# One core, four chained layers: first mixes gathered per tile, block searches spread over the tiles, cache gathers issued set by set

## The chip, the cores and the metric

The kernel runs on one core of one Trainium2 chip. The time is the device time of that core in microseconds (us), lower is better. A core has TensorE (PE; its weight loads are PEld), VectorE (DVE), ScalarE (ACT), GpSimd (POOL) and the sync queue (SP). Each has its own instruction stream and they meet only through semaphores. Transfers are issued by SP, ACT or POOL and carried by 16 DMA engines. On-chip memory is SBUF, 128 partitions wide; TensorE writes to PSUM (`banks`).

## The reference

`x` is (128, 32, 256) float32. Four layers are each added to `x`:

```
x = x + einsum('bct,bcd->bdt', x, w0[itok_B_1_198])          # layer 0, 200 mixes of 32x32
x = x + attention(x, tables=itok_Bx257, kv_lens=itok_B_37)    # layer 1
x = x + einsum('bct,bcd->bdt', x, w2[itok_B_0_7])             # layer 2, 8 mixes
x = x + einsum('bct,bcd->bdt', x, w3[itok_B_0_7]) + bias[itok_B_0_7]   # layer 3

# attention: 8 query heads, 4 key heads of 32, 32 new tokens per item
q, k, v = x @ Wq.T, x @ Wk.T, x @ Wv.T ; q, k = rope(rms(q)), rope(rms(k)), pos = kv_lens + t
k_blocks[table[pos // 16], :, pos % 16] = k ; v_blocks likewise    # blocks of 16 tokens
scores over the last 128 positions, softmax, times v, times Wo
```

The block ids in the tables are drawn at random, so items can share blocks, and the last writer of a block row wins.

## The kernel before

Four batch items of 32 channels fill 128 partitions and make a tile; there are NT = 32 tiles. After a set-up there are two stages.

**Set-up.** GpSimd gathers one row of `w0` per item (4 KB) into `xmix` (line 319); the sync queue stores it to DRAM (`d_w[0]`, line 277) and loads it back in tile layout as `wc` (line 279). A gather of table rows (line 323) gives each item's 11 block ids (`blk`), and two gathers of whole 16 KB blocks (`items`, line 331) copy the blocks that the new tokens fall in. The sync queue stores them to the DRAM tensor `fresh` (line 285), and one direct transfer on ACT's queue writes zeros to it (line 639). VectorE finds for each item which other items write the same blocks: a comparison (`below`, `later`), counts by TensorE, and then eleven searches over 384 numbers (line 488), which yield the rows for the new tokens (`toki`) and for the windows (`widx`: old rows in the cache, new rows in `fresh`).

**Stage A, projection,** is a software pipeline over slots `s`; each engine's `a_slot(s)` does its step for tile s minus a fixed lag. GpSimd spreads the 32x32 mixes of tile s + 1 to a block-diagonal 128x128 (`expand`, lines 335 to 338; SBUF to SBUF); TensorE applies it (line 796), transposes (801, 802), projects to q, k, v (811) and transposes q (821): 12 matmul rows in the profile for a tile. ScalarE copies, squares, takes the root, and computes 18 of 32 masks before the tiles and 14 in them. VectorE normalises and rotates (lines 551 to 585). GpSimd scatters the 128 new key and value rows of tile s - 7 to `fresh` (line 373); the first scatter waits for all block stores (`s_items` 48). At tile 5's scatter (k == 5) GpSimd also waits for `s_w23d`, the store of the combined mixes of layers 2 and 3 (line 281), before it gathers them.

**Stage B, attention,** works on windows: NW = 64, two per tile, each with the rows of two items, 88 partitions of 4 KB, in a ring of RING = 8 slots. A window is filled twice: `old_rows(w)` gathers from the cache (line 344), `new_rows(w)` gathers from `fresh` over it (line 351) and waits for the old rows to have landed; rows out of bounds are skipped. The slot is free again when TensorE has transposed the window's keys (`s_kt`) and the sync queue's four value moves (line 300, SBUF to SBUF) have landed. Per step j (half a tile, one head group) TensorE does scores(j + 2), keys(j + 4) and the transposes of the probabilities (859); per tile also values (875), the spreading of reciprocals (884), the projection (891) and the mix of layers 2 and 3 (897). VectorE adds masks and takes maxima (597), and copies probabilities from PSUM (628). ScalarE does the exponentials (722). The order of GpSimd and of the sync queue in this stage is:

```
for n in range(NT):                      # GpSimd, w = RING + 2 n
    new_rows(w - 2), new_rows(w - 1); old_rows(w), old_rows(w + 1); expand(...)
for W in range(NW + 4):                  # sync queue
    values(W)                            # waits for window W and for s_pv, W - VRING + 1
    if W % 2 == 1: n = (W - 5) // 2; wait x4 of n; store output n
```

`x4`, the finished tile, has two buffers.

Of the kernel before, what the change touches and what calls it, by code (L numbers as in the profile page):

```python
# [10 lines left out]
ALU = mybir.AluOpType  # L11
# [32 lines left out]
VRING = 4  # L44
SRING = 3
KRING = 8

# [33 lines left out]
def build(nc, x, choices, spread_choices, tables, bias, w0, w2, w2t, w3, wqkv, wo, q_scale, k_scale,  # L81
# [3 lines left out]
    with ctx:  # L85
# [59 lines left out]
        cov = pcut(NI * BLOCK // 2).bitcast(BF16)  # L145
        p_tok = pcut(T)
# [26 lines left out]
        zeros = cut(ROW)  # L173
# [24 lines left out]
        ft_i = smalli[:, 64:64 + NT]  # L198
        st_i = smalli[:, 96:96 + NT]
# [20 lines left out]
        s_x = [sem(f"x_loaded{k}") for k in range(3)]  # L220
# [9 lines left out]
        s_pairs, s_cnt, s_cnt2 = sem("item_pairs"), sem("last_counts"), sem("later_counts")  # L230
        s_tokm, s_biasm, s_pwin, s_spread = sem("token_rows_ready"), sem("biases_ready"), sem("window_rows_ready"), sem("indices_spread")
        s_tidx, s_bnd = sem("indices_ready"), sem("mask_bounds_ready")
# [37 lines left out]
        def _(sp):  # L270
            sp.dma_start(smalli[:, 0:3], choices).then_inc(s_cho, 16)
            sp.dma_start(kvt_i, spread_choices).then_inc(s_spc, 16)
            for k, w in enumerate((w2, w2t, w3)):
                sp.dma_start(wsubj[:, k], w.rearrange("s c d -> c s d")).then_inc(s_wsubj, 16)
            sp.dma_start(xall[:, 0:NT // 4, :], xv[:, 0:NT // 4, :]).then_inc(s_x[0], 16)
# [7 lines left out]
            for k in range(2):  # L283
                sp.wait_ge(s_itemg[k], 16)
                sp.dma_start(newv[2 * k], items[:, k]).then_inc(s_items, 16)
            sp.dma_start(xall[:, NT // 4:NT // 2, :], xv[:, NT // 4:NT // 2, :]).then_inc(s_x[1], 16)
            sp.dma_start(xall[:, NT // 2:NT, :], xv[:, NT // 2:NT, :]).then_inc(s_x[2], 16)
# [26 lines left out]
        def _(pool):  # L314
            pool.memset(zeros, 0.0).then_inc(s_zero, 1)
            pool.memset(ones_f, 1.0)
            pool.memset(ones, 1.0).then_inc(s_ones, 1)
            pool.wait_ge(s_cho, 16)
            pool.indirect_dma_start(out=xmix[:, :], out_offset=None, in_=w0.rearrange("n c d -> n (c d)"),
# [75 lines left out]
            for s in range(1, NT + 7):  # L395
                a_slot(s)
# [565 lines left out]
```

## Time and profile before

| | |
|---|---|
| Time, 3 runs | 450.39 us median, 448.71 to 457.47 |
| Profiled execution | 449.91 us, span 448.1 us |
| PE | 365.5 us busy (82%), 6026 instructions |
| DVE | 285.8 us (64%) |
| ACT | 248.1 us (55%) |
| POOL | 208.7 us (47%) |
| DMA moved | 63.44 MB, mean 142 GB/s |

The span is one execution. A busy PE is not a PE at its full clock: the profile gives the granted clock of a stretch as a share of 2.4 GHz, and in a slice at 0.5 it is at 1.2 GHz. Stage A lies between about 34 and 137 us, stage B after it. The idle time of an engine that is not the bottleneck costs nothing; what counts is which wait ends last.

### The profile page before, as it was taken

The page shows a single profiled execution, that of the slowest core. Times are in us where ns is not written, and L with a number is a line of the kernel's source. Part 1 is how long each engine was busy: PE and PEld are TensorE (multiplying, and loading weights), DVE is VectorE, ACT ScalarE, POOL GpSimd, SP SyncE. Part 2 cuts the span into 40 slices and gives each one's busy share as a digit, 9 for nine tenths or more (in the row PEclk, how much of TensorE's full clock was granted, in tenths as well). Part 3 has the DMA queues.
Part 4 walks back from the last instruction along what each step waited for, and adds up shares of the span by engine and source line. Part 5 has one row for each costly group of instructions (what it writes and reads, how often), then busy time and mean ns, then how long its engine had stood idle before and what let it go on. Part 6 is the DMA issues. An engine that isn't in the chain of part 4 may idle for free.

```text
span 448.1 us, 15974 instructions
## 1 busy us (share of the span) xinstructions
PE 365.5 (82%) x6026; PEld 244.9 (55%) x6026; DVE 285.8 (64%) x1021; ACT 248.1 (55%) x912; POOL 208.7 (47%) x239
## 2 busy tenths in 40 slices
PE   1409799999979698889887979679869897889885
PEld 0205466666644375666565656456647675656663
DVE  4880999889992275647474656655664573755772
ACT  3854477776652564744464745665563744655561
POOL 3204556458735544445355454644554455544200
PEclk9999999999999798989698989998996996988997
DMA  7999715112211855655756646675565655665430
GB/s 233 413 346 357 236 39 158 41 37 77 79 59 55 175 119 135 146 134 124 125 135 142 156 113 135 155 156 135 131 145 141 141 131 125 142 150 137 101 80 26
DMA packets 71068, 63.44 MB, mean 142 GB/s; under 512 B 28283, under 2 KB 63147, under 8 KB 70480
## 3 DMA queue, kind: packets, MB, share of 16 engines
q0 software_dynamic: 20608, 31.64, 27.4%
q1 hardware_dynamic: 47600, 27.43, 24.1%
q10 hardware_dynamic: 2784, 3.35, 2.3%
q8 instruction: 49, 0.80, 0.8%
q14 instruction: 27, 0.22, 0.2%
HBM read 58.02 MB, written 15.76 MB: 165 GB/s over the span
## 4 chain that ended last, share of the span: by engine, by line
DMA 36%; PE 15%; issue 11%; POOL 5%; DVE 1%; POOLq 0%; ACT 0%; DVEq 0%
DMA win<-cache,widx 27%; DMA win<-fresh,widx 9%; POOL win L351 4%; PE banks L859 4%; PE banks L891 3%; PE banks L875 3%; PE banks L840 2%; PE banks L850 2%; PE banks L884 1%; DVE work L628 1%; POOL win L344 1%; DMA fresh<-work,toki 1%; PE banks L897 0%; POOLq L351 0%; POOLq L344 0%
## 5 line engine op out<-in xcount | busy, mean ns | idle before, releaser
L351 POOL DMA_INDIRECT win<-fresh,widx x64 | 67.6, 1056 | 116.1 <-DMA win<-cache,widx 101.5
L722 ACT ACTIVATE work<-work 128x176 f32<-128x176 f32 x256 | 109.4, 431 | 0.7 <-DVE work L597 0.6
L628 DVE COPY work<-banks 96x1024 f32<-96x1024 f32 x64 | 78.1, 1221 | 37.7 <-PE banks L859 37.1
L714 ACT COPY work<-banks 128x352 f32<-128x352 f32 x64 | 28.7, 449 | 115.4 <-PE banks L840 115.2
L597 DVE CUSTOM_DVE_ANT_0 work<-banks,masks 128x176 f32<-128x176 f32 x256 | 71.4, 334 | 15.6 <-PE banks L850 15.0
L344 POOL DMA_INDIRECT win<-cache,widx x64 | 67.2, 1049 | 26.1 <-issue 21.0
L859 PE MATMUL banks<-cst,work 128*96 128x128 f32 x512 | 78.3, 303 | 0.0
L859 PEld LDWEIGHTS banks<-cst,work 128*96 128x96 f32 x512 | 61.7, 139 | 4.6 <-issue 1.4
L840 PE MATMUL banks<-cst,win 88*128 88x88 f32 x256 | 33.4, 255 | 37.7 <-DMA win<-fresh,widx 37.1
L811 PE MATMUL banks<-wqkv_sb,work 128*128 128x512 f32 x128 | 60.8, 598 | 0.0
L840 PEld LDWEIGHTS banks<-cst,win 88*128 88x128 f32 x256 | 23.8, 147 | 56.1 <-issue 54.5
L722 ACT ACTIVATION_READ_ACCUMULATOR work<-work 128x1 f32 x256 | 48.5, 189 | 0.0
L618 DVE TENSOR_TENSOR work<-banks,work 128x256 f32<-128x256 f32 x32 | 13.6, 425 | 54.3 <-issue 48.6
L875 PE MATMUL banks<-work 96*32 96x64 f32 x2048 | 40.4, 234 | 6.4 <-issue 4.1
L373 POOL DMA_INDIRECT fresh<-work,toki x32 | 34.2, 1069 | 19.5 <-DVE work L585 11.7
L850 PE MATMUL banks<-work,qt 32*32 32x176 f32 x2048 | 41.4, 356 | 1.9 <-ACT work L714 1.1
L891 PE MATMUL banks<-wo_sb,work 128*128 128x256 f32 x128 | 41.1, 448 | 0.7 <-DVE work L618 0.7
L875 PEld LDWEIGHTS banks<-work 96*32 96x32 f32 x2048 | 34.0, 118 | 11.6 <-issue 5.4
L796 PE MATMUL banks<-xall,work 128*128 128x256 f32 x64 | 20.6, 409 | 15.4 <-POOL work L336 15.4
L891 PEld LDWEIGHTS banks<-wo_sb,work 128*128 128x128 f32 x128 | 25.2, 219 | 14.3 <-issue 11.8
L811 PEld LDWEIGHTS banks<-wqkv_sb,work 128*128 128x128 f32 x128 | 22.2, 194 | 15.6 <-issue 15.6
L742 ACT ACTIVATE work<-banks,biast 128x256 f32<-128x256 f32 x32 | 15.2, 475 | 24.6 <-PE banks L897 24.6
(136 smaller groups left out, 507.7 us busy)
## 6 DMA issues: line engine op xcount, KB each, us to landing
work<-win SPq DMA_DIRECT2D x256, 48.0 KB
fresh<-win SPq DMA_DIRECT2D x2, 2048.0 KB, 9.4
out<-work SPq DMA_DIRECT2D x32, 128.0 KB
xall<-x SPq DMA_DIRECT2D x2, 1024.0 KB, 14.0
fresh<-work ACTq DMA_DIRECT2D x1, 2048.0 KB, 27.6
xall<-x SPq DMA_DIRECT2D x1, 2048.0 KB, 19.7
d_w<-xmix SPq DMA_DIRECT2D x2, 512.0 KB, 4.4
win<-cache,widx POOLq DMA_INDIRECT x64, 5.4
```

The source lines that it names most:

```text
L344: pool.indirect_dma_start(out=win[0:WP, r].rearrange("p o e -> p (o e)"), out_offset=None, in_=partv[0], in_offset=bass.IndirectOffsetOnAx ...
L351: pool.indirect_dma_start(out=win[0:WP, r].rearrange("p o e -> p (o e)"), out_offset=None, in_=partv[1], in_offset=bass.IndirectOffsetOnAx ...
L373: pool.indirect_dma_start(out=rowv, out_offset=bass.IndirectOffsetOnAxis(ap=toki[:, k:k + 1], axis=0), in_=kvr[r], in_offset=None, bounds_ ...
L597: ins = v.tensor_tensor_reduce(runs(prob[u % SRING][:, g], WR), runs(ps[g][:, 0:KEYS], WQ), runs(masks[:, u // GSZ], WQ), 1.0, MASKED * 25 ...
L628: v.tensor_copy(pts[0:PR, (j // GSZ) % 2, j % GSZ].rearrange("p (r k) -> p r k", r=2), pspt[0:PR]).then_inc(s_pc, 1)
L722: e = a.activation(p, p, ACT.Exp, bias=nmax[u % SRING][:, g:g + 1], scale=-1.0, accum_out=rsum[n % 2][:, G * h + g:G * h + g + 1])
L811: last = mm(psq[k % 4][:, :], x1t[k % 2][:, d], wqkv_sb[:, d, :], start=(d == 0), stop=(d == 1))
L840: last = nc.tensor.transpose(psm[:, WP * o:WP * (o + 1)], win[0:WP, w % RING, o, 0:P], ident[0:WP, 0:WP])
L850: last = mm(ps[g][T * b:T * (b + 1), 0:KEYS], qt[r, n, b, h], kt[(2 * n + b // 2) % 4][r, :, b % 2], start=True, stop=True)
L859: last = nc.tensor.transpose(pspt[0:PR, q // 4, P * (q % 4):P * (q % 4 + 1)], prob[u % SRING][:, g, PR * c:PR * (c + 1)], ident)
L875: last = mm(pso[HD * g:HD * (g + 1), 2 * T * b:2 * T * (b + 1)], vals[W % VRING][0:PR, e, c, HD * g:HD * (g + 1)], pts[0:PR, n % 2, :, fir ...
L891: last = mm(psm[:, 0:D], ot[n % 2][:, h].rearrange("p b t -> p (b t)"), wo_sb[:, h, :], start=(h == 0), stop=(h == 1))
```

## The change

The parts, each in the code below:

- Tiles 0 to 15 get their mix directly: one gather per tile of 128 rows of 128 bytes of `w0`, one row per partition, in sets of 1, 1, 2, 4 and 8 tiles (`DIRECT`). The way through DRAM stays for tiles 16 to 31 (`EARLY`) and is issued later. The item block gathers stand behind the first tiles' work on GpSimd.
- Of the eleven searches three stay ahead of the tiles (those for the new tokens), eight stand in slots 8 to 15, and the window rows are made in slots 17 to 19 (`SPREAD`).
- All 32 masks are computed between the tiles' work on ScalarE. The zeros are written after the combined mixes are copied.
- The sync queue loads x in four parts, block stores ahead of the mix store, the last x part and then the combined mixes' store behind it.
- Stage B: `old_rows(w)` and `new_rows(w - 3)` alternate; `VRING` is 8; output n is stored at W = 2 n + 9.

```diff
-VRING = 4
+VRING = 8
+BEHIND = 3
+AFTER = 9
+DIRECT = [(0, 1), (1, 2), (2, 4), (4, 8), (8, 16)]
+EARLY = 16
+SPREAD = 19
...
         def _(sp):
             sp.dma_start(smalli[:, 0:3], choices).then_inc(s_cho, 16)
+            sp.dma_start(mix_i, spread_mix).then_inc(s_spm, 16)
...
+            sp.dma_start(xall[:, 2:8, :], xv[:, 2:8, :]).then_inc(s_x[1], 16)
+            sp.dma_start(xall[:, 8:NT // 2, :], xv[:, 8:NT // 2, :]).then_inc(s_x[2], 16)
+            for k in range(2):
+                sp.wait_ge(s_itemg[k], 16)
+                sp.dma_start(newv[2 * k], items[:, k]).then_inc(s_items, 16)
             sp.wait_ge(s_mixg[0], 16)
             sp.dma_start(d_w[0], xmix[:, :]).then_inc(s_mixd[0], 16)
             sp.wait_ge(s_mixd[0], 16)
-            sp.dma_start(wc[:, :, :], mixv[0]).then_inc(s_mix[0], 16)
+            sp.dma_start(wc[:, EARLY:NT, :], mixv[0][:, EARLY:NT, :]).then_inc(s_mix[0], 16)
+            sp.dma_start(xall[:, NT // 2:NT, :], xv[:, NT // 2:NT, :]).then_inc(s_x[3], 16)
             sp.wait_ge(s_w23s, 1)
             sp.dma_start(d_w23.rearrange("s (c d) -> c s d", c=T), wsubj[:, 3]).then_inc(s_w23d, 16)
...
-            for W in range(NW + 4):
+            for W in range(NW + AFTER - 1):
                 if W < NW:
                     values(W)
-                n = (W - 5) // 2
+                n = (W - AFTER) // 2
...
+            def mix_rows(q):
+                for n in range(*DIRECT[q]):
+                    pool.indirect_dma_start(out=wc[:, n, :], out_offset=None, in_=w0.rearrange("n c d -> (n c) d"),
+                                            in_offset=bass.IndirectOffsetOnAxis(ap=mixrow_i[:, n:n + 1], axis=0),
+                                            bounds_check=w0.shape[0] * T - 1, oob_is_err=False).then_inc(s_direct[q], 16)
...
+            pool.wait_ge(s_mixr, 1)
+            mix_rows(0)
+            mix_rows(1)
             pool.wait_ge(s_row, 1)
...
+            mix_rows(2)
...
+            def first_mix(q):
+                a, b = DIRECT[q]
+                pool.wait_ge(s_direct[q], 16 * (b - a))
+                add_eye(a, b)
...
+            mix_rows(3)
+            first_mix(2)
+            pool.wait_ge(s_eye, 3)
             for s in range(1, NT + 7):
                 a_slot(s)
+                if s == 1:
+                    pool.wait_ge(s_tab, 16)
+                if s <= 2:
+                    item_blocks(s - 1)
+                if s == 3:
+                    mix_rows(4)
+                if s == 4:
+                    pool.wait_ge(s_cho, 16)
+                    pool.indirect_dma_start(out=xmix[:, :], out_offset=None, in_=w0.rearrange("n c d -> n (c d)"),
...
-            for n in range(NT):
-                w = RING + 2 * n
-                for k in (w - 2, w - 1):
-                    if RING <= k < NW:
-                        new_rows(k)
-                for k in (w, w + 1):
-                    if k < NW:
-                        old_rows(k)
-                wait(pool, s_l2, n - 1)
-                expand(wbd2[n % 2], mix[:, n, :], s_w23)
+            for w in range(RING, NW + RING):
+                if w < NW:
+                    old_rows(w)
+                if RING <= w - BEHIND < NW:
+                    new_rows(w - BEHIND)
+                n = (w - RING) // 2
+                if (w - RING) % 2 == 1:
+                    wait(pool, s_l2, n - 1)
+                    expand(wbd2[n % 2], mix[:, n, :], s_w23)
...
             def a_slot(s):
                 if s == 6:
-                    take_indices()
+                    take_tokens()
+                if SPREAD - 11 <= s < SPREAD - 3:
+                    found(s - (SPREAD - 11))
+                if s == SPREAD - 2:
+                    window_rows()
+                if s == SPREAD:
+                    take_windows()
...
+                for n in ((2 * s, 2 * s + 1) if s < 4 else (s + 4,)):
+                    if n < NT:
+                        mask(n)
```

How instructions move, in three places. The first is GpSimd in stage B, before (L351 new rows, L344 old rows, L336 the spreading of a mix):

```order
L351 DMA win<-fresh,widx 88x1024 x8
L344 DMA win<-cache,widx 88x1024 x2
L336 TENSOR_TENSOR work<-mix,cst 128x128
L351 DMA win<-fresh,widx 88x1024 x2
L344 DMA win<-cache,widx 88x1024 x2
```

and now (L365 new rows, L358 old rows, L350 the spreading):

```order
L365 DMA win<-fresh,widx 88x1024 x8
L358 DMA win<-cache,widx 88x1024 x2
L350 TENSOR_TENSOR work<-mix,cst 128x128
L358 DMA win<-cache,widx 88x1024 x2
L365 DMA win<-fresh,widx 88x1024
L350 TENSOR_TENSOR work<-mix,cst 128x128
L358 DMA win<-cache,widx 88x1024
L365 DMA win<-fresh,widx 88x1024
L358 DMA win<-cache,widx 88x1024
L365 DMA win<-fresh,widx 88x1024
```

Before, two new-row gathers follow directly on two old-row gathers of the same windows; now three old-row gathers stand between the old rows and the new rows of a window.

The second is GpSimd from its start to the first scatter, before (L319 the mix gather, L323 table rows, L326 biases, L331 item blocks, L384 the identity added to mixes, L336 the spreading, L373 the scatter):

```order
L319 DMA xmix<-w,smalli 128x1024
L323 DMA smalli<-tables,smalli 128x11
L326 DMA qt<-bias,smalli 128x32
L331 DMA win<-cache,smalli 128x4096 x2
L384 TENSOR_TENSOR work<-work,cst 128x128
L336 TENSOR_TENSOR work<-work,cst 128x128 x2
L384 TENSOR_TENSOR work<-work,cst 128x896
L336 TENSOR_TENSOR work<-work,cst 128x128 x7
L373 DMA fresh<-work,toki 6144x256
```

and now, from the third set of gathers on (L331 a tile's mix rows, L336 item blocks, L405 the identity added, L350 the spreading, L431 the mix gather, L434 biases, L394 the scatter; ahead of these rows stand the first four gathers, the table rows and the first two tiles' spreading):

```order
L331 DMA work<-w,smalli 128x32 x4
L405 TENSOR_TENSOR work<-work,cst 128x64
L350 TENSOR_TENSOR work<-work,cst 128x128
L336 DMA win<-cache,smalli 128x4096
L350 TENSOR_TENSOR work<-work,cst 128x128
L336 DMA win<-cache,smalli 128x4096
L405 TENSOR_TENSOR work<-work,cst 128x128
L350 TENSOR_TENSOR work<-work,cst 128x128
L331 DMA work<-w,smalli 128x32 x8
L350 TENSOR_TENSOR work<-work,cst 128x128
L431 DMA xmix<-w,smalli 128x1024
L434 DMA qt<-bias,smalli 128x32
```

Sixteen gathers have come in, and both item block gathers stand behind eight of them.

The third is VectorE in stage A, now, at a tile of slots 8 to 15 (L539 the search, L605 the reciprocal, L616 and L620 the rotation, L627 the scaling, L633 the sum of squares, L639 the new keys); before, the same rows stand there without the search:

```order
L539 SCALAR_TENSOR_TENSOR qt,small<-qt,small 128x384
L605 RECIPROCAL work<-work 128x12
L616 TENSOR_TENSOR work<-work 128x256
L616 TENSOR_TENSOR work<-work 128x128
L620 TENSOR_TENSOR work<-work 128x256
L620 TENSOR_TENSOR work<-work 128x128
L627 TENSOR_TENSOR work<-banks,work 128x384
L633 TENSOR_REDUCE work<-work 128x12
L639 TENSOR_TENSOR work<-work 128x128
```

One search has come in per tile, at its head.

## Rows read from the trace of the kernel before

**Rows 1.** The chain of waits of the page, by line, share of the span.

```profile
DMA win<-cache,widx 27%; DMA win<-fresh,widx 9%; POOL win L351 4%; PE banks L859 4%; PE banks L891 3%; PE banks L875 3%; PE banks L840 2%; PE banks L850 2%; PE banks L884 1%; DVE work L628 1%; POOL win L344 1%; DMA fresh<-work,toki 1%; PE banks L897 0%; POOLq L351 0%; POOLq L344 0%
```

**Rows 2.** Windows: stretch, length, busy of PE, PEld, DVE, ACT, POOL, clock, DMA share, GB/s.

```profile
0.00:34.00 34.00, 6.58 (x37) 3.29 (x37) 22.93 (x83) 19.78 (x50) 7.73 (x15) 1.00 0.97 328
85.00:110.00 25.00, 25.00 (x108) 15.08 (x107) 22.70 (x71) 17.80 (x62) 16.58 (x22) 1.00 0.15 48
290.00:350.00 60.00, 50.16 (x1154) 36.42 (x1155) 35.95 (x138) 33.64 (x137) 29.73 (x33) 0.91 0.61 141
```

**Rows 3.** Waits between 150 and 430 us: who for whom, total us, times, longest.

```profile
POOL win L351 <- DMA win<-cache,widx: 101.5, 29, 6.6
PE banks L840 <- DMA win<-fresh,widx: 35.3, 24, 3.1
SPq L309 <- ACT work L742: 26.6, 19, 3.6
```

**Rows 4.** Timeline of GpSimd, one turn: start, length, what, in brackets idle before.

```profile
340.22 1.06 POOL L351 DMA_INDIRECT win<-fresh,widx  x1 [3.50 <-DMA win<-cache,widx]
...
342.94 1.04 POOL L344 DMA_INDIRECT win<-cache,widx  x1 [0.30 <-issue]
344.29 1.05 POOL L344 DMA_INDIRECT win<-cache,widx  x1 [0.30 <-issue]
345.37 0.42 POOL L336 TENSOR_TENSOR work<-mix,cst 128x128 f32<-128x128 f32 x1
348.97 1.06 POOL L351 DMA_INDIRECT win<-fresh,widx  x1 [3.19 <-DMA win<-cache,widx]
```

**Rows 5.** Timeline of TensorE: value products of tiles 0, 1, 27, 28.

```profile
162.21 1.10 PE L875 MATMUL banks<-work 96*32 96x64 f32 x64 [0.16 <-DVE work L628]
169.30 1.09 PE L875 MATMUL banks<-work 96*32 96x64 f32 x63
...
412.37 1.10 PE L875 MATMUL banks<-work 96*32 96x64 f32 x64
...
420.23 0.49 PE L840 MATMUL banks<-cst,win 88*128 88x88 f32 x4 [1.30 <-DMA win<-fresh,widx]
420.65 1.10 PE L875 MATMUL banks<-work 96*32 96x64 f32 x64
```

**Rows 6.** Value moves: timeline of one tile, and the line's durations (ns min/median/max).

```profile
301.70 5.42 SPq L300 DMA_DIRECT2D work<-win  x8
...
L300 SPq DMA_DIRECT2D work<-win x256: 582/600/1822, 147.0 to 433.8; - x128
```

**Rows 7.** New-row gathers, line 351: durations (ns min/median/max) and landing.

```profile
L351 POOL DMA_INDIRECT win<-fresh,widx x64: 1039/1055/1074, 142.2 to 416.5; - x64
...
DMA to landing us min/median/max: 5.6/6.2/9.4
```

**Rows 8.** Timeline of the set-up and the first tiles, several engines.

```profile
4.64 1.19 POOL L319 DMA_INDIRECT xmix<-w,smalli  x1 [3.30 <-DMA smalli<-choices]
...
18.93 12.32 SPq L281 DMA_DIRECT2D d_w<-wsubj  x1
...
20.14 0.62 DVE L488 SCALAR_TENSOR_TENSOR qt<-qt,small 128x384 f32<-128x384 f32 x1
...
33.98 2.04 PE L796 MATMUL banks<-xall,work 128*128 128x256 f32 x4 [15.10 <-POOL work L336]
...
49.36 3.73 POOL L336 TENSOR_TENSOR work<-work,cst 128x128 f32<-128x128 f32 x1 [3.06 <-PE banks L796]
...
55.35 0.41 POOL L336 TENSOR_TENSOR work<-work,cst 128x128 f32<-128x128 f32 x1
```

**Rows 9.** Transfers by line: count, KB each, median us from issue to landing.

```profile
fresh<-win SPq DMA_DIRECT2D x2, 2048.0 KB, 9.4
...
win<-cache,smalli POOLq DMA_INDIRECT x2, 13.1
...
xmix<-w,smalli POOLq DMA_INDIRECT x1, 7.7
```

More of the change, by code:

```diff
@@ L428, in lag @@
                 dve.wait_ge(s_dve, steps[0] - 1)
+            dve.wait_ge(s_spm, 16)
+            dve.wait_ge(s_cst, 16)
+            v.tensor_scalar(mixrow_i, mix_i, float(T), const("t"), ALU.mult, ALU.add).then_inc(s_mixr, 1)
             dve.wait_ge(s_cho, 16)
@@ L448, in _ @@
             v.tensor_scalar(fmask, iota(BLOCK), f_f, None, ALU.is_equal)
-            for s in range(NI):
-                v.tensor_scalar(below[:, s], iota(B * NI), const("item", 1, s), None, ALU.is_lt)
-            link(v.tensor_tensor(ang, pos.unsqueeze(2).broadcast_to([P, NT, HD // 2]),
-                                 inv.unsqueeze(1).broadcast_to([P, NT, HD // 2]), ALU.mult))
-            magic = 1.5 * 2.0 ** 23
-            v.tensor_tensor(p_low, p_ft, p_low, ALU.max)
-            link(v.tensor_scalar(turn, ang, 1.0 / (2 * math.pi), magic, ALU.mult, ALU.add))
+            link(v.tensor_tensor(p_low, p_ft, p_low, ALU.max))
             v.tensor_tensor(centre[:, :], p_low, p_ft, ALU.add)
@@ L459, in _ @@
             v.tensor_scalar(reach[:, :], reach[:, :], 0.5 * MASKED, -MASKED * (0.5 * (WINDOW - 1) + 0.25), ALU.mult, ALU.add).then_inc(s_bnd, 1)
+            for s in range(NI):
+                ins = v.tensor_scalar(below[:, s], iota(B * NI), const("item", 1, s), None, ALU.is_lt)
+            link(ins)
             dve.wait_ge(s_tab, 16)
@@ L464, in _ @@
                             blk[:, SPAN:SLOTS].unsqueeze(1).broadcast_to([P, B, NI]), ALU.mult).then_inc(s_diag, 1)
-            c1 = 6.28125
-            c2 = float(np.float32(math.floor((2 * math.pi - c1) * 2.0 ** 21) / 2.0 ** 21))
-            c3 = float(np.float32(2 * math.pi - c1 - c2))
-            link(v.tensor_scalar(turn, turn, magic, None, ALU.subtract))
-            for cc in (c1, c2):
-                link(v.scalar_tensor_tensor(ang, turn, -cc, ang, ALU.mult, ALU.add))
             dve.wait_ge(s_row_ready, 1)
@@ L488, in _, with found @@
+            dve.wait_ge(s_gain, 4)
+            dve.wait_ge(s_trig, 3)
+            for m in range(2):
+                ropes_of(m, 0, NT // 4)
+            def found(j):
                 lag(v.scalar_tensor_tensor((chosen, spread[:, 0:B * NI])[j % 2], item_row, blk[:, j:j + 1], last_num,
                                            ALU.is_equal, ALU.mult, accum_out=rep[:, j:j + 1]))
+            dve.wait_ge(s_cnt, 1)
+            v.scalar_tensor_tensor(lasts, ps[7][:, B * NI:B * NI + 48], 0.0, cov, ALU.is_equal, ALU.mult)
@@ L830, in _ @@
                 a_slot(s)
+                if s == 0:
+                    item_rows()
+                if s == 2:
+                    item_counts()
                 if s >= NT + 2:
```

238 lines of the change are left out of this document (123 added, 115 removed).

## The prediction

> **What bounds the kernel now.** I read the chain of waits first, then the windows, then who waits for whom, and last the timeline of one engine at a time. The chain is led by gathers: 27% of the span is the landing of old cache rows, 9% the landing of new rows [rows 1]. The windows show two stages with different limits. In the first, projection, stage TensorE is busy for all 25.00 us of a 25 us window; 108 matmuls stand there at 12 a tile, so a tile takes 25/9 = 2.8 us and TensorE is the bound [rows 2]. In the attention stage no engine is full: in 60 us TensorE is busy 50.16, at a clock of 0.91, VectorE 35.95, ScalarE 33.64, GpSimd 29.73, and the transfers hold 0.61 of the DMA engines [rows 2]. The waits say why: GpSimd sits 101.5 us before its new-row gathers until the old-row gather of the same window has landed, TensorE 35.3 us for new rows, and the sync queue 26.6 us for finished outputs, with value moves queued behind them [rows 3]. One turn of GpSimd's loop is plain: new rows at 340.22, then old rows at 342.94 and 344.29, an expansion, and the next new rows only at 348.97, after 3.19 us idle [rows 4]. The queue holds 1.35 us per gather, so four gathers and the expansion are 4 x 1.35 + 0.43 = 5.8 us; the rest of each turn is landing time that nothing on GpSimd covers.
>
> The period is read from TensorE's value products: tile 0 at 162.21, tile 28 at 420.65, so (420.65 - 162.21)/28 = 9.23 us a tile [rows 5]. Its own floor shows where the ring of windows was still full: 169.30 - 162.21 = 7.09 us; and late, 420.65 - 412.37 less the 1.30 us wait = 6.98 us [rows 5].
>
> **The change, part by part.**
>
> **Gathers one by one in the attention stage.** GpSimd now issues the old rows of window w and then the new rows of w - 3. Nothing is removed: 64 gathers of each kind stay, 1.35 us of queue each. What goes is the wait on a landing. Between the old rows of w and the new rows of w stand three further windows; even at GpSimd's own pace that is 3 x 2.7 = 8.1 us, against a landing of at most 348.97 - 342.94 = 6.0 us from the first of the two old-row gathers [rows 4]. The added order has a price too: the new rows of w stand behind the old rows of w + 3, which need the ring slot of w - 5, so they can go out when TensorE has transposed the keys of w - 5. They must land before the keys of w: five windows, or four where the expansion in between waits for the mix of two tiles before. Four windows at half of 7.1 us are 14.2 us, the landing is 6.2 us median and 9.4 us at most [rows 7], plus 2.7 us of queue. It fits, so the 101.5 us are late for nobody and TensorE is the next bound.
>
> **Value buffers 4 to 8, outputs nine windows behind.** A value move then waits for products of eight windows before, not four, and an output is asked for when it has long been made, so the 26.6 us disappear. The two output buffers are kept: the output of n must be stored before tile n + 2 is finished, and it is issued about three window steps, some 10 us, before that. Cost nothing, covered by those steps; without that cover ScalarE would stall in line. The sync queue's work stays: eight moves in 5.42 us, and an output taken as one more at 0.6 us, 6.1 us a tile with the gaps [rows 6]. That is under 7.1 but is the nearest rival.
>
> **The sum here.** At 9.23 us a tile the loads of the others, from [rows 2] times 9.23/60, are VectorE 5.5, ScalarE 5.2, DMA 0.61 x 9.23 = 5.6 us. All stay under TensorE's 7.0 to 7.1. I take 7.1, the measured full-ring tile: 28 x (9.23 - 7.1) = 59.6 us saved. Filling the new, deeper ring (the new rows of window 8 stand behind the old rows of 11, and those behind the value moves of window 3) costs at most one landing wait of a few us: I take 2. The end, 448.1 - 420.65 = 27 us, is unchanged. Attention: 59.6 - 2 = 57.6 us less. Bounds: 6.98 gives 63; 7.9, where transfers at 5.6/7.1 = 0.79 load slow the sync queue or a landing, gives 28 x 1.33 = 37.
>
> **The first stage.** Its first product is at 33.98 us, after 15.10 us idle [rows 8], since the first mix is gathered, stored (sync queue) and loaded again. Now tile 0 needs one gather of 128-byte rows. No row shows such a gather. The nearest is the mix gather of 4 KB rows beside the same traffic, 7.7 us [rows 9]; the ends are 5.6, the shortest landing of a gather with few bytes [rows 7], and 13.1, the item blocks' [rows 9]. I take 7.7. Issued near 5 us (the gather of today starts at 4.64 [rows 8]), it lands near 12 to 13 and tile 0 starts near 15: 19 us earlier. I do not let this stand as the gain, because GpSimd's queue has grown by 16 gathers: 16 x 1.35 = 21.6 us, and the one mix gather stays, only later. In the order of issue tiles 2 to 4 come at about 20 to 25 us, then the set of eight gathers (10.8 us) and two more put tile 5 at about 36 and tiles 6 to 8 at about 40. After that the first scatter needs the item blocks stored: item gathers at about 21 and 23 us, landing 13.1 us, then the stores, 9.4 us [rows 9]: 45 to 46 us. The expansion of tile 9 is behind that scatter: about 47 to 49 us, against 55.35 now [rows 8]. So 7 of the 19 us are left at tile 9.
>
> From there VectorE pays: eight of eleven block searches, 0.62 us each [rows 8], stood before the first tile and now stand one in each of eight tiles. VectorE is at 22.70 of 25 us there [rows 2], 0.25 us free a tile, so about 0.37 us of each search shows: 3 us; the window rows and their copies, some ten short operations, add about 2. The masks moved in on ScalarE (17.80 of 25 us, now one per tile, not one in two) fit. The store of the combined mixes is moved behind the big x load on the sync queue; its issue took 12.32 us behind a full queue before [rows 8], when nobody needed it. GpSimd needs it at its sixth scatter, near 59 us, and it may land at 58 to 65: 0 to 6 us, I take 2. Net: 7 - 3 - 2 - 2 = 0. Bounds: +10 (slower) where the item stores or that store come late, -10 where the queue drains sooner.
>
> How the shared port counts: an expansion of 0.4 us took 3.73 us at 49.36, while VectorE ran four two-input operations without a pause [rows 8]. The Trainium skill, SBUF - State Buffer, section "Who interferes with whom", says that a VectorE operation with two SBUF inputs and a GpSimd operation that reads SBUF lock each other out for a whole instruction, and the trace agrees. By that rule each moved search, two SBUF inputs, could hold up one expansion for its length, which would put 8 x 0.62 = 5 us on the first stage instead of 3.
>
> **The sum.** 449.91 (the profiled execution, span 448.1 and 1.8 around it) - 57.6 - 0 = 392. The median of the runs shown is 450.39, 0.5 above that, so the same to a fraction of a per cent.
>
> **The rivals.**
> *A nearly full second resource.* The sync queue at 6.1 us a tile or the DMA engines at 0.79 set 7.5 to 8 us. For: one value move took 1822 ns where the median is 600 [rows 6]; in the first 34 us the engines are at 0.97 [rows 2] and everything lands slowly. Against: 14% of room on the queue. At 7.9: 449.9 - 37 = 413. Chance 0.22.
> *The early start is kept.* If the item blocks land before GpSimd gets there, and the searches hide, the first stage is 12 to 19 us shorter: 392 - 15 = 377. Against it is GpSimd's queue, counted above. 0.10.
> *The wait is only renamed.* Old rows may be issued no earlier than their slot is free; if slot, landing and queue were the whole period, the order would not matter: 449. Against: the landing wait ends last in almost every turn, and four windows cover it. 0.05.
> *Descriptor writing becomes the bound.* A denser VectorE keeps GpSimd from writing descriptors. It decides once a gather holds the queue for (9.23 - 0.43)/4 = 2.2 us instead of 1.35; at 2.6 the period is 10.8 and the time 449.9 + 28 x 1.6 = 495. The 3.73 us row speaks for it; the 64 new-row gathers at 1039 to 1074 ns, with VectorE busy 60% of that time, speak strongly against [rows 7]. 0.03. The Trainium skill's page SBUF - State Buffer, "SBUF: two separate sides", warns of just this for gathers issued from GpSimd while VectorE runs its two-port copies; the large copies here read PSUM, and no such stretching is in the trace.
>
> **How the numbers follow.** Forecast, TensorE-bound attention and an almost unchanged first stage: 0.60, from 382 to 403. With the second resource and part of the early start the range 378 to 414 leaves out about 0.15 to 0.2. A measurement of this kernel tells about 2% from no change. Faster by over 2%: 0.60 + 0.22 + 0.10, and some of the renamed wait, 0.93; within 2%: 0.04; slower: 0.03.
>
> **What would show it.** Right: value products 7.0 to 7.3 us apart, granted clock near 1.0 through the attention stage, no GpSimd wait on old rows, TensorE in most of the chain. GpSimd should then wait for TensorE's key products. In the first stage: first product near 15 us, a hole between tiles 4 and 5 (GpSimd's queue) and one at tile 9 (item stores), tiles 2.8 us apart later and about 3.1 during the searches. Wrong: if TensorE still waits for new rows in most tiles, if its value products wait for value moves, or if GpSimd waits for the store of the combined mixes for more than 6 us. The step I trust least is the first stage.

## The result: 6% faster, at 423.5 us where 392 was forecast

On the same occasion the kernel before took 453.93 us (448.71 to 458.04) and the changed one 423.52 us (420.12 to 424.27); the ratio is 0.941 [0.931, 0.950]. A second occasion gave 423.17 us and 0.924 [0.918, 0.930]. Faster, but 31.5 us above the forecast of 392 and outside the range of 378 to 414. The profiled execution took 424.0 us, span 422.2. Here and below a time is the median of all executions, and a ratio compares only the fast ones, since some executions of every kernel are 1.5% and more above its fastest (the profiled one of b_stageb is such).

The page of the changed kernel, with busy time, share of the span and instruction counts, and its chain of waits by engine and by line:

```profile
PE 365.4 (87%) x6026; PEld 240.3 (57%) x6026; DVE 288.0 (68%) x1022; ACT 244.5 (58%) x912; POOL 223.2 (53%) x259
...
PE 53%; issue 7%; DMA 5%; SPq 2%; DVE 1%; POOL 0%; ACT 0%; POOLq 0%; DVEq 0%
PE banks L922 14%; PE banks L938 9%; PE banks L954 9%; PE banks L913 8%; PE banks L903 7%; PE banks L947 4%; PE banks L960 3%; DMA win<-fresh,widx 2%; DMA work<-win 2%; SPq L310 2%; DVE work L682 1%; DMA fresh<-work,toki 1%; POOL fresh L394 0%; DVE work L620 0%; POOL win L358 0%
```

The chain is now TensorE's. The old-row landing that held 27% of it [rows 1] is gone from the list. The waits of the changed kernel from 150 to 430 us (total us, times, longest):

```profile
POOL work L350 <- PE banks L960: 79.9, 28, 6.7
...
PE banks L938 <- issue: 14.5, 9, 3.2
POOL win L358 <- DMA work<-win: 5.4, 3, 2.6
...
PE banks L913 <- issue: 2.8, 4, 1.3
PE banks L903 <- DMA win<-fresh,widx: 2.3, 1, 2.3
```

GpSimd's 101.5 us before its new rows [rows 3] have gone, and TensorE's 35.3 us before new rows are 2.3. GpSimd now waits for TensorE, as it should when TensorE sets the pace. But two rows are unlike what was forecast: TensorE stood 14.5 + 2.8 us before value and score products (L938, L913) with "issue" as the reason, that is, for nothing the profile can name. The windows (columns as in [rows 2]) show the same gap:

```profile
0.00:34.00 34.00, 18.68 (x66) 9.62 (x66) 19.46 (x60) 15.80 (x40) 23.34 (x34) 1.00 0.87 284
85.00:110.00 25.00, 24.52 (x111) 15.01 (x110) 22.57 (x70) 19.90 (x69) 17.18 (x21) 1.00 0.16 51
240.00:300.00 60.00, 55.12 (x1260) 39.12 (x1258) 39.63 (x150) 34.60 (x140) 33.11 (x36) 0.96 0.64 154
290.00:350.00 60.00, 52.33 (x1208) 37.04 (x1216) 37.66 (x148) 33.83 (x138) 31.62 (x35) 0.94 0.64 152
```

From 290 to 350 us TensorE is busy 52.33 of 60 us, not the near 60 of a full bound. Its value products, from the changed kernel's timeline:

```profile
159.31 1.58 PE L938 MATMUL banks<-work 96*32 96x64 f32 x64 [0.35 <-DVE work L682]
...
304.74 1.10 PE L938 MATMUL banks<-work 96*32 96x64 f32 x64
311.83 1.10 PE L938 MATMUL banks<-work 96*32 96x64 f32 x64
...
394.85 1.10 PE L938 MATMUL banks<-work 96*32 96x64 f32 x64
```

Tile 0 is at 159.31 and tile 28 at 394.85: 8.41 us a tile, against 9.23 before [rows 5]. Undisturbed tiles are 311.83 - 304.74 = 7.09 us, the number of the forecast; several exist, most are longer. The spans divide as: first value product 162.21 to 159.31, -2.9; 28 x (9.23 - 8.41) = -22.9; the end 27.4 to 27.3. Together -25.9, which is 448.1 to 422.2.

### The profile page after: what moved, and what is told of

It reads as the page before. It is cut to its first block, busy times and chain, and to the rows that moved or that the text cites. A ratio compares the mean times of both kernels' runs of the same rounds, so it can differ in the third digit from the quotient of the medians.

```text
span 422.2 us, 16021 instructions
## 1 busy us (share of the span) xinstructions
PE 365.4 (87%) x6026; PEld 240.3 (57%) x6026; DVE 288.0 (68%) x1022; ACT 244.5 (58%) x912; POOL 223.2 (53%) x259
## 4 chain that ended last, share of the span: by engine, by line
PE 53%; issue 7%; DMA 5%; SPq 2%; DVE 1%; POOL 0%; ACT 0%; POOLq 0%; DVEq 0%
PE banks L922 14%; PE banks L938 9%; PE banks L954 9%; PE banks L913 8%; PE banks L903 7%; PE banks L947 4%; PE banks L960 3%; DMA win<-fresh,widx 2%; DMA work<-win 2%; SPq L310 2%; DVE work L682 1%; DMA fresh<-work,toki 1%; POOL fresh L394 0%; DVE work L620 0%; POOL win L358 0%
## 5 line engine op out<-in xcount | busy, mean ns | idle before, releaser
L682 DVE COPY work<-banks 96x1024 f32<-96x1024 f32 x64 | 77.9, 1218 | 28.6 <-PE banks L922 27.4
L358 POOL DMA_INDIRECT win<-cache,widx x64 | 67.9, 1062 | 34.1 <-issue 24.4
L365 POOL DMA_INDIRECT win<-fresh,widx x64 | 66.4, 1038 | 21.6 <-issue 21.3
L922 PE MATMUL banks<-cst,work 128*96 128x128 f32 x512 | 71.8, 286 | 0.0
L867 PE MATMUL banks<-wqkv_sb,work 128*128 128x512 f32 x128 | 64.6, 630 | 0.0
L922 PEld LDWEIGHTS banks<-cst,work 128*96 128x96 f32 x512 | 56.9, 131 | 3.7 <-issue 0.7
L938 PE MATMUL banks<-work 96*32 96x64 f32 x2048 | 41.0, 223 | 17.1 <-issue 14.5
L350 POOL TENSOR_TENSOR work<-mix,cst 128x128 f32<-128x128 f32 x32 | 12.6, 392 | 80.0 <-PE banks L960 79.9
L938 PEld LDWEIGHTS banks<-work 96*32 96x32 f32 x2048 | 33.3, 110 | 23.5 <-issue 16.6
L913 PE MATMUL banks<-work,qt 32*32 32x176 f32 x2048 | 41.7, 338 | 5.4 <-issue 2.8
L394 POOL DMA_INDIRECT fresh<-work,toki x32 | 33.6, 1051 | 20.6 <-DVE work L639 15.1
L954 PE MATMUL banks<-wo_sb,work 128*128 128x256 f32 x128 | 39.5, 433 | 1.4 <-DVE work L672 0.7
L903 PE MATMUL banks<-cst,win 88*128 88x88 f32 x256 | 32.5, 251 | 6.0 <-DMA win<-fresh,widx 2.6
L954 PEld LDWEIGHTS banks<-wo_sb,work 128*128 128x128 f32 x128 | 23.5, 204 | 13.4 <-issue 11.3
L851 PE MATMUL banks<-xall,work 128*128 128x256 f32 x64 | 21.6, 422 | 9.7 <-POOL work L350 5.7
```

The lines of the kernel that those rows point to most:

```text
L358: pool.indirect_dma_start(out=win[0:WP, r].rearrange("p o e -> p (o e)"), out_offset=None, in_=partv[0], in_offset=bass.IndirectOffsetOnAx ...
L365: pool.indirect_dma_start(out=win[0:WP, r].rearrange("p o e -> p (o e)"), out_offset=None, in_=partv[1], in_offset=bass.IndirectOffsetOnAx ...
L394: pool.indirect_dma_start(out=rowv, out_offset=bass.IndirectOffsetOnAxis(ap=toki[:, k:k + 1], axis=0), in_=kvr[r], in_offset=None, bounds_ ...
L682: v.tensor_copy(pts[0:PR, (j // GSZ) % 2, j % GSZ].rearrange("p (r k) -> p r k", r=2), pspt[0:PR]).then_inc(s_pc, 1)
L867: last = mm(psq[k % 4][:, :], x1t[k % 2][:, d], wqkv_sb[:, d, :], start=(d == 0), stop=(d == 1))
L903: last = nc.tensor.transpose(psm[:, WP * o:WP * (o + 1)], win[0:WP, w % RING, o, 0:P], ident[0:WP, 0:WP])
```

## What stops TensorE for "issue"

Two products of one tile in the changed kernel's timeline of TensorE:

```profile
235.86 0.49 PE L903 MATMUL banks<-cst,win 88*128 88x88 f32 x4
236.29 0.74 PE L938 MATMUL banks<-work 96*32 96x64 f32 x35
238.94 1.07 PE L938 MATMUL banks<-work 96*32 96x64 f32 x29 [1.91 <-issue]
```

Sixty-four matmul instructions without a semaphore between them are cut after the 35th, for 1.91 us. The page's queue table (packets, MB, share of the DMA engines) has a queue that no line of the kernel uses:

```profile
q8 instruction: 49, 0.80, 0.8%
```

Counting matmuls, weight loads and the other instructions, TensorE's stream has 12533 instructions: 49 packets of 16384 bytes, 256 instructions each. In the 28 tiles, 13 instructions start over 0.5 us after the one before them with no semaphore to wait for, 20.7 us in all counted from start to start, and all 13 are at one place modulo 256 (instruction 193). Each ends 1.2 to 1.6 us after such a packet has ended; the one above arrived from 236.5 to 237.5. My theory from here on was **late code**: TensorE stops at the border of a block of instructions until the next block has come, and other transfers make it late. At clean speed a tile is 359 instructions in 7.09 us, so a block lasts 5.1 us on average. A packet starts a median 2.4 us after TensorE has crossed the border before it, and up to 5.35.

The other loss is the clock: 20.5 us of the 28 tiles were granted at half, 1.2 GHz, against 51.2 us before. TensorE had been standing before each fall. The fall at 170.6 us follows 2.3 us of waiting for new rows; the other four, 17 us of half clock, come during or within 2 us after a pause for code (212.1, 238.9, 297.1 and 339.9 us). Not every pause is followed by one: those at 257.0 and 381.2 are not. The Trainium skill, TensorE: Matmul & The Clock Gate, section "Part 1: The HAM clock gate", says that activity releases the throttle. By that rule a pause can cost twice; the trace agrees for those four, and x_nogather below, with 6.0 us of pauses, has no half clock at all.

## The experiments

Period is that of value products over the 28 tiles; pauses are counted as above, in one execution of each kernel. How far that varies is shown by kernels profiled twice: the changed kernel had 20.7 and 22.6 us of pauses at periods of 8.41 and 8.57, and x_shift, which is the same kernel as v_shift16, 15.2 and 12.6 us at 8.07 and 7.88. Ratios are to the kernel before on the same chip.

**b_stageb**: the kernel before, with the alternating gathers, eight value buffers and outputs nine windows behind, but its old first stage.

> The kernel before with all of the attention stage's changes (gathers one by one with the new rows three windows behind, 8 value buffers, outputs nine windows behind) and nothing of the front. Theory: the whole gain comes from this stage, a tile goes from 9.23 to about 8.4 us, 28 tiles x 0.8 = 23 us less: about 427 us, ratio 0.95. Rival (the front carries a good part, since its first product is 20 us earlier): 435 us or more, ratio 0.97 or above.

426.58 us, ratio 0.938 [0.918, 0.958]; its slowest execution, 428.21 us, is 20 us under the fastest of the kernel before on that chip, 448.53. Period 8.35, 21.4 us of pauses. The gain of the whole change, within the intervals, is here.

**a_front**: the reverse, the new first stage with the old attention stage.

> The changed kernel with the attention stage put back as it was (paired gathers, 4 value buffers, outputs five windows behind). Theory: the front is worth 3 us, the difference of the first value product (162.2 before, 159.3 after): about 447 us, ratio 0.99 to 1.0. Rival (the front carries the gain): 435 us or less.

451.31 us, 0.996 [0.991, 1.001]. First value product at 159.95, period 9.39. The front is worth about 2 us by the ratio, and no more than 4 by its interval. In the traces the first value product comes at 161.3 to 166.3 us in the six kernels with the old front, and at 158.2 to 161.9 in the eight with the new front and no idle products.

**b_alt** and **b_vout**: the two halves of the attention change, each alone.

```diff
 # b_alt
-            for n in range(NT):
-                w = RING + 2 * n
...
+            for w in range(RING, NW + RING):
+                if w < NW:
+                    old_rows(w)
+                if RING <= w - 3 < NW:
+                    new_rows(w - 3)
 # b_vout
-VRING = 4
+VRING = 8
-                n = (W - 5) // 2
+                n = (W - 9) // 2
```

> The kernel before with the order of gathers alone: old rows of w, then new rows of w - 3; 4 value buffers and outputs as before. Theory: the landing wait of 101.5 us on GpSimd was the bound, so this alone gives most of the stage's 23 us: 427 to 435 us, ratio 0.95 to 0.97. Rival: new rows of w - 3 stand behind old rows of w, which wait for value moves held back by 4 buffers and by the output, so that the wait is only renamed: ratio 0.98 to 1.02.

> The kernel before with 8 value buffers and outputs nine windows behind alone; gathers in pairs as before. Theory: the sync queue's 26.6 us of waits were nobody's bound, GpSimd still waits for every landing: ratio 0.99 to 1.0, GpSimd's wait on old rows still about 100 us. Rival: value moves and slots were part of the bound: ratio 0.98 or less.

b_alt: 472.34 us, 1.050 [1.036, 1.063], slower; both the 427 to 435 us and the rival's 0.98 to 1.02 missed it. b_vout: 452.87, 1.000 [0.995, 1.006], with GpSimd still 93.0 us before its new rows from 160 to 400 us, as expected. Waits of b_alt in the same stretch:

```profile
POOL win L344 <- DMA work<-win: 104.5, 24, 6.6
...
PE banks L839 <- DMA win<-fresh,widx: 49.6, 25, 4.5
...
SPq L309 <- ACT work L741: 59.5, 18, 6.1
```

GpSimd's wait for the landing is gone, and 104.5 us stand before the *old* rows instead (L344), for the value moves that free a window's slot. Those moves are in the sync queue behind an output store that waits for ScalarE (59.5 us). The wait was renamed and got longer.

**b_alt_v8** and **b_alt_o9** add one of the two companions each to b_alt: eight value buffers, or outputs nine windows behind.

> The kernel before with the gathers one by one and 8 value buffers, outputs still five windows behind. Gathers alone made it 5% slower: GpSimd waited 104.5 us for value moves. Theory (the value moves are held by the output ahead of them in the sync queue, 59.5 us of waits there against 29.8 for products): buffers alone do not free it, 450 us or more. Rival (the buffers were what held them): 427 to 435 us.

> The kernel before with the gathers one by one and outputs nine windows behind, still 4 value buffers. Theory: the output's wait goes, but a value move of W still waits for the products of W - 4, which come at about the same time, so GpSimd still waits for value moves: 440 to 470 us. Rival (the output alone held them): 427 to 435 us.

456.82 us, 1.016 [1.011, 1.022], and 497.82, 1.108 [1.098, 1.118]. Neither is enough, and the second is outside the 440 to 470 us expected. Their rows, first b_alt_v8's:

```profile
POOL win L344 <- DMA work<-win: 91.2, 24, 5.8
...
SPq L309 <- ACT work L741: 77.8, 25, 6.5
```

and b_alt_o9's:

```profile
POOL win L344 <- DMA work<-win: 100.6, 21, 5.8
...
SPq L78 <- PE banks L874: 96.6, 23, 7.6
```

With buffers alone the queue stands before outputs (L309); with late outputs alone it stands before moves whose buffer is still read by value products (L78). Only both clear it. That o9 is slower than b_alt itself goes with 85 us of half clock; which part of it the clock makes was not separated.

**What delays the code.** Two kernels leave out work of the changed one, each run once; the waits that hang on that work are loosened with it, and not all of them are shown:

```diff
 # x_nogather: gathers of windows 8 and later left out
-                if w < NW:
-                    old_rows(w)
-                if RING <= w - BEHIND < NW:
-                    new_rows(w - BEHIND)
-                pe.wait_ge(s_win[w % RING], 16 * (w // RING + 1))
+                pe.wait_ge(s_win[w % RING], 16)
 # x_novalues: value moves of windows 8 and later left out
+                if W < VRING:
...
```

> The changed kernel without the window gathers after the first eight windows (rows of cache and new rows; the attention then works on stale rows), TensorE's instructions the same. Theory (TensorE stops at every 256th instruction of its stream until the next 16 KB of code have come, and the transfers of code are delayed by the other transfers): the pauses at those places, 21.5 us in 28 tiles of the changed kernel, fall below 5 us, half-clock time falls too, a tile takes 7.1 to 7.3 us, span 385 to 392 us. Rival A (code arrives at its own slow pace whatever the traffic): pauses stay near 20 us and the tile near 8.2. Rival B (no code at all, the pauses are value products waiting for value moves): pauses stay, at any place of the stream.

> The changed kernel without the value moves after the first eight windows (value products use stale values), TensorE's instructions the same. This takes 384 small packets a window out of the sync queue's traffic and leaves the gathers. Theory as before, and it tells which traffic delays the code: if the small packets, pauses below 7 us and tiles near 7.3; if the gathers' 4 KB packets, pauses near 15 to 20 us. Rival B (value products wait for value moves): all pauses in value products go, whatever their place in the stream.

x_nogather: 395.52 us, period 7.37, 6.0 us of pauses, no half clock. x_novalues: 409.83 us, 7.91, 12.6 us, 13.7 us at half. From 240 to 300 us, x_nogather and then x_novalues:

```profile
240.00:300.00 60.00, 56.56 (x1391) 40.91 (x1389) 43.65 (x166) 39.55 (x160) 3.19 (x8) 1.00 0.32 78
```

```profile
240.00:300.00 60.00, 58.67 (x1439) 42.08 (x1441) 45.19 (x170) 39.62 (x161) 37.21 (x41) 1.00 0.45 118
```

TensorE issues the same stream in both, and the transfers beside it are fewer: 0.32 and 0.45 of the DMA engines, against 0.64. The start of a packet after the crossing has a median of 1.3 us (at most 3.5) and of 1.8 (5.0), against 2.4 (5.35). So the theory held for the gathers, a little short of its numbers (pauses under 5 us and a tile of 7.1 to 7.3 were expected). For the moves it is not shown: x_shift and v_shift16 below, which keep all transfers, have the same median of 1.8 us (at most 5.7 and 5.0) and about the pauses and period of x_novalues, whose 12.6 us lie between the two cases that were expected. One thing was not held apart either: x_nogather takes away GpSimd's issuing of the gathers (3.19 us busy of 60, against 33.11) together with the transfers.

**x_shift, v_shift16, v_shift7**: small idle products before the attention stage (16, 16, 7), which only move every later instruction along the stream.

```diff
+            for _ in range(16):
+                mm(ps[0][:, 0:T], ident, xall[:, 0, 0:T], start=True, stop=True)
```

> The changed kernel with 16 tiny idle products (64 instructions of TensorE) ahead of the attention stage. Theory (code in pieces of 256 instructions): all pauses over 0.5 us without a releaser still stand at places that are 193 beyond a multiple of 256, counted from the first instruction, so they hit code 64 instructions earlier than before; total and time about the same (span 418 to 428 us). Rival (the pause belongs to a step of the tile): the pauses stay in the same instructions of the value products and their places move to 1 beyond a multiple of 256.

417.09 us, 15.2 us of pauses (9), again all at instruction 193 modulo 256, so in the program they now cut elsewhere. TensorE's timeline, first two cuts of the changed kernel, then three of x_shift:

```profile
195.08 0.64 PE L938 MATMUL banks<-work 96*32 96x64 f32 x28 [1.32 <-issue]
...
257.00 0.31 PE L938 MATMUL banks<-work 96*32 96x64 f32 x4 [1.75 <-issue]
```

```profile
230.47 0.38 PE L940 MATMUL banks<-work 96*32 96x64 f32 x10 [1.75 <-issue]
...
271.56 0.41 PE L940 MATMUL banks<-work 96*32 96x64 f32 x11 [2.28 <-issue]
...
312.84 0.42 PE L940 MATMUL banks<-work 96*32 96x64 f32 x13 [1.07 <-issue]
```

In the changed kernel a cut leaves 28 to 32 value instructions of a tile, or 3 to 9; in x_shift it leaves 8 to 13, and none cuts a tile in its middle. A stall that belonged to the data or the line would have stayed in its place. The next two are timed beside the changed kernel:

> The kernel of the shift by 64 instructions once more, timed. One look gave 417.1 us. Theory: which places of a tile the 256-instruction borders hit decides how long the pauses are, so the shift is worth something steady, 415 to 420 us. Rival (that look was chance): 423.5 us, as the changed kernel.

> The changed kernel with 7 tiny idle products, a shift by 28 instructions, half the distance of 51 at which borders fall in the tile over five tiles. Theory: pauses over 0.5 us again at 193 beyond multiples of 256; total differs from 423.5 by the places that are hit, 412 to 430 us, no sign is forecast. Rival (place does not matter): 423.5 within 1.5 us.

416.17 us (0.919 [0.912, 0.925]) and 421.56 (0.927 [0.921, 0.934]), beside 423.17 (0.924 [0.918, 0.930]) for the changed kernel on the same chip:

> The changed kernel again, on the same chip as the three others, so that they can be compared: 423.5 us, 420 to 426.

The intervals of all three overlap, so what a shift is worth, if anything, these runs do not tell apart.

**x_halfvalues**: half of the value products left out, 295 instructions a tile for 359.

```diff
-                        for c in range(2):
+                        for c in range(1):
```

> The changed kernel with half of the value products (one of the two halves of keys is left out), 295 instead of 359 instructions a tile and 0.5 us less work. Theory: without pauses a tile would be 7.09 - 0.52 = 6.6 us; a block of 256 then lasts 5.7 us instead of 5.1, so the pauses fall to 5 to 12 us in 28 tiles and the tile takes 6.8 to 7.5 us, over 0.9 us less than now. Rival (pauses have nothing to do with the instruction count): a tile loses the 0.5 us alone, 7.9 us.

395.44 us in one run, period 7.37, clean tile 6.64, 11.2 us of pauses, all as expected. The period falls by 1.04 us where the clean tile falls by 0.45. The DMA share in the stage is 0.78, higher than in any other of these kernels there, so 0.64 is no ceiling.

**v_recips**: the result kept, but 2 full-width products make the spread reciprocals where 8 narrow ones stood a tile; VectorE takes the reciprocal of 256 columns for it.

> The changed kernel with the eight small matmuls that spread the reciprocals (32 instructions a tile) replaced by two of full width (8 instructions); VectorE writes the reciprocals 32 times wide. 335 instructions a tile instead of 359, a tile without pauses about 6.95 us, a block of 256 instructions lasts 5.3 instead of 5.06 us. Theory (pauses for code are what is left): pauses over 28 tiles fall from 21 to 12 to 16 us, the tile from 8.41 to about 7.95, total about 411 us (406 to 418). Rival (the instruction count does not matter): only the shorter matmuls count, 28 x 0.14 = 4 us, 419 us or more.

429.29 us, 0.950 [0.944, 0.955], not the 406 to 418 us expected. The pauses fell to 6.4 us, below the 12 to 16 expected, and the time did not follow, because of one row (durations in ns min/median/max, first and last start, form):

```profile
L678 DVE RECIPROCAL work<-work x32: 1741/1743/1748, 153.4 to 410.7; 128x256 f32<-128x256 f32 x32
```

Over 8 columns it is 193 ns, so 6.25 ns a column, in line before the next tile. The clean tile went to 7.65 us and semaphore gaps to 31.4 us. The Trainium skill, VectorE: DVE Perf Modes, section "First, the fixed hardware budget", says that Reciprocal is an iterative divide; the row agrees, since a copy of 256 columns takes 293 ns (below).

**v_wide**: the same two products, with the reciprocal of 8 columns spread by a copy, and **v_wide16**, the same with the 16 idle products.

```diff
-                    v.reciprocal(rinv[n % 2], rsum[n % 2]).then_inc(s_rl, 1)
+                    link(v.reciprocal(rone, rsum[n % 2]))
+                    v.tensor_copy(rinv[n % 2].rearrange("p (k d) -> p k d", d=HD),
+                                  rone.unsqueeze(2).broadcast_to([P, GSZ * G, HD])).then_inc(s_rl, 1)
...
-                    for g in range(G):
...
+                    last = mm(psr[:, P * h:P * (h + 1)], rinv[n % 2][:, P * h:P * (h + 1)], ident, start=True, stop=True)
```

> The changed kernel with two full-width matmuls for the reciprocals, as before, but VectorE takes the reciprocals of 8 numbers and copies them 32 times wide, since a reciprocal of 256 numbers took 1.74 us and made a clean tile 7.65 us. Theory (pauses for code): clean tile 7.1 to 7.2 us, pauses 6 to 12 us in 28 tiles as with 335 instructions before, tile 7.4 to 7.6, total 396 to 406 us. Rival (removing instructions gains nothing): 415 us or more.

> The same with a shift by 64 instructions. With 335 instructions a tile the borders fall 20 apart in the tile, not 51, so every place is hit now and then. Theory: the shift no longer matters, within 1.5% of the kernel without it. Rival: the shift gives its 6 us here too.

411.90 us, 0.918 [0.910, 0.926], and 408.71, 0.912 [0.903, 0.919]. In v_wide:

```profile
L679 DVE RECIPROCAL work<-work x32: 191/193/198, 154.1 to 396.2; 128x8 f32<-128x8 f32 x32
L680 DVE COPY work<-work x32: 293/293/316, 154.4 to 396.4; 128x256 f32<-128x256 f32 x32
```

193 + 293 ns where 1743 stood. The clean tile is 7.09 us, exactly as in the changed kernel, so the two dozen instructions that went had cost no time of their own; yet the period is 7.90 where it was 8.41, with pauses of 12.8 us for 20.7. The expectation was 7.4 to 7.6 and 396 to 406 us, so it missed. Its rival (removing instructions gains nothing, 415 us or more) is not excluded: on this chip the kernel before took 450.0 us, on that of the changed kernel's 0.924 [0.918, 0.930] it took 453.5, and the two ratios overlap, though v_wide's is clear of the first occasion's 0.941 [0.931, 0.950]. v_shift16, which removes nothing, has the same period (7.88) and the same ratio (0.919) as v_wide. v_wide16 has period 7.65, 7.2 us of pauses and no half clock, and is the fastest of the kernels that compute the full result, 41 us under the kernel before; its interval overlaps those of v_wide and of v_shift16. That fewer instructions give fewer pauses fits these traces; that they make the kernel faster is not shown.

## Why the prediction was wrong

**Wait on the old rows' landing: right.** 101.5 us before, none after, and TensorE's wait for new rows fell from 35.3 to 2.3 us.

**Value buffers and outputs "cost nothing": right for the sum, incomplete as an account.** They are no mere cover. Without both, the alternating order loses 5% (b_alt) and turns into the rival *the wait is only renamed*, in a worse form than I gave it. I treated the three edits as separate terms; b_alt + b_vout would say +5%, and together they give -6%.

**The period, "I take 7.1": the step that failed.** It measured 8.41, so the term 28 x (9.23 - 7.1) = 59.6 was worth 22.9. The clean tile is 7.09 as read from [rows 5]; what I took for TensorE's pace over 28 tiles was its pace while nothing interrupts it. The missing 28 x (8.41 - 7.09) = 37 us can be told from the trace when each tile is laid over a clean one, instruction by instruction: 21.7 us more at the borders of blocks of code, 8.0 us more at other waits and gaps of over 0.15 us, and 7.0 us in which instructions follow each other more slowly, 5.1 of these in the stretches at half clock. The trace before had it: four such pauses, 5.1 us, at the same places of the stream. From its timeline of TensorE:

```profile
172.47 0.32 PE L875 MATMUL banks<-work 96*32 96x64 f32 x1 [2.08 <-issue]
...
311.66 0.31 PE L875 MATMUL banks<-work 96*32 96x64 f32 x6 [1.02 <-issue]
```

In a tile of 9.23 us they were rare, since TensorE waited elsewhere while code arrived. The slower kernels say the same with the same stream: 0.6 us of pauses at a period of 10.52 (b_alt_o9), 2.3 at 9.90 (b_alt), 5.1 at 9.39 (a_front), against 20.7 at 8.41. At 7.1 us a tile the blocks are used up faster than they always come.

**Granted clock "near 1.0": wrong**, 0.94 to 0.96; most of the half clock came with the pauses.

**The rivals.** *A nearly full second resource* named 7.5 to 8 us a tile, and 413 us, nearer than the forecast; but its cause is not what happened. The sync queue is not full (from 160 to 400 us it stands 37.7 us before windows that have still to land, and TensorE only 2.3), and x_halfvalues runs at 0.78 DMA share. What came faster when the gathers were left out is the code. *The early start is kept* is refuted by a_front. *Descriptor writing* is refuted too: VectorE is busier than before, the gathers hold GpSimd a mean 1.04 and 1.06 us, and GpSimd waits for TensorE.

**The first stage: net 0, measured -2.9, within the bounds, but in part by luck.** First product, tile 5, the end of the wait before the spreading of tile 8, the expansion of tile 9, in the changed kernel's timelines of TensorE and GpSimd:

```profile
14.58 1.22 PE L851 MATMUL banks<-xall,work 128*128 128x256 f32 x2
...
36.15 0.70 PE L851 MATMUL banks<-xall,work 128*128 128x256 f32 x2 [3.70 <-POOL work L350]
...
46.61 0.73 POOL L405 TENSOR_TENSOR work<-work,cst 128x256 f32<-128x256 f32 x1 [6.36 <-DMA work<-w,smalli]
...
49.59 0.42 POOL L350 TENSOR_TENSOR work<-work,cst 128x128 f32<-128x128 f32 x1
```

"Near 15", "about 36" and "47 to 49" were forecast. The last came nearly true by another wait. The prediction had the first scatter wait for the item blocks' stores; GpSimd stood instead 6.36 us for the last of the eight gathers of mix rows, issued at 34.66 and landed at 46.54, 11.9 us where 7.7 were taken. The stores landed at 47.56, a quarter of a microsecond before GpSimd came to ask for them. The terms after it were off too. Tile 9 starts 8.7 us earlier than before (50.80 for 59.46), and so does tile 13 (62.03 for 70.69): the tiles stay 2.8 us apart under the searches, not 3.1. The wait for the store of the combined mixes, 5.7 us (0 to 6 forecast, 2 taken), takes 3.8 of the lead by tile 15, tile 20 takes 1.4 more, and 3.1 us are left at the last tile. Nineteen microseconds of early start really end as about three.

**The range.** Its upper end rested on a second resource at 7.9 us a tile. Nothing in it stood for "the bound engine does not run at its clean pace for 200 us", though TensorE's own "issue" rows of before had that name.

**Still open.** Which requests hold up a code packet, and in which of the DMA engines' queues, was not separated, nor was the gathers' traffic from GpSimd's issuing of them. Whether the value moves delay code at all, and whether fewer instructions or a shift make the kernel faster, is inside the spread of these runs. In v_wide16 some 7 us of pauses are left.

## What to carry to other kernels

Before an engine is taken as the next bound at its best tile's pace, count its instructions per microsecond and look in its timeline for gaps marked "issue" inside runs of like instructions; if they come at one place modulo 256 instructions, the stream itself is late, and the best tile's pace will not hold over the whole stage; here the stalls of the kernel before had hidden most of these pauses. Fewer instructions or fewer gathers beside them are what to try, and to time on one chip. An order of a queue, the depth of the buffers behind it and the place of the outputs in it are one edit: here the parts alone gave +5.0% and 0.0%, together -6.2%. Read a wide form of an operation from a row before it replaces a narrow one.

## What the runs showed of the hardware

- TensorE's code comes in 16384-byte packets of 256 instructions over a queue of its own, each a median 1.16 us long; with 0.64 of the DMA engines in use the packet started up to 5.35 us after the crossing before it, and TensorE stopped for 0.5 us and more at 13 of the borders of 28 tiles, 20.7 us in all.
- With the gathers left out (their issue on GpSimd with them) those pauses were 6.0 us and the half clock 0, with the same stream. With a period of 10.52 us for 8.41 they were 0.6 us.
- A reciprocal on VectorE took 193 ns for 8 columns and 1743 ns for 256; a copy of 256 columns took 293 ns.
